# Moving one of two low-half subtractions of an attention step from DVE to POOL

## The chip, the core and the metric

One core of a Trainium2 chip runs the whole program: TensorE (PE), VectorE (DVE), ScalarE (ACT), GpSimd (POOL), the SyncE queue (SP) and the DMA engines. The metric is the device time of one execution in microseconds; three executions of the kernel before took 445.82, 446.0 and 447.37 us.

## The reference

Input x is 16 sequences of 128 tokens with 256 numbers, the context has the same shape. Everything is float32.

```
x = x + tanh(g_xattn) * retention(layernorm(x), ctx, ctx)
x = x + tanh(g_ffn)   * moe(layernorm(x))

retention(Q, K, V): 16 heads of 16; q, k rotated and scaled (xpos);
    scores = (q @ k.T) * decay_mask;  out = scores @ v

moe(x): logits = x @ router_w (8 experts); softmax; top 2, weights renormalised
    h = gelu(x @ w1[e] + b1[e])           256 -> 1024
    out = sum over the two chosen of weight * (h @ w2[e] + b2[e])
```

## The kernel before

**Stages.** An attention stage walks over the 16 sequences, one step (`step`, n = 0 to 15, with some work of n + 2, n - 1 and n - 2 pipelined into it) for each. Then come the routing, and an expert stage over tiles of 128 or 256 rows.

**Weights in two halves.** The expert weights are used as a bf16 high half plus a bf16 low half. While the attention stage runs, SP loads them, half an expert per step (L390 to L399), into one large buffer, and they are split in chunks of 1024 columns: ACT writes the high half (`split_high`, L545: a cast) and DVE the low half (`split_low`, L690: raw minus high half, 128x1024). 24 of the 32 chunks are split in the 16 steps, three per pair: `split_here` (L308) gives an even step two chunks, an odd step one. The other eight follow after the loop and in the first two expert tiles. A chunk's parts are written where the raw data of the chunk two before it lay (`BEHIND` = 2), so the cast of chunk q waits for the low half of q - 2.

**Order within a step.** Each engine has its own order, written out by hand, and semaphores between them.
- DVE: residual and statistics (L680, L640, L632), mask of one score bank (L686), k rotation (L650, L651, L656), second layer norm x2n (L703), q rotation (L660, L663, L669), low half or halves of weights (L692), low half of x2n (L709), low half of q (L673).
- ACT: three score copies (L556), x2T, kT and qT copies (L559, L562, L564), high half of the first chunk (L549), high half of k (L573), high half of the second chunk in an even step (L549), outT (L580), high half of x2n (L583), high half of q (L586).
- POOL: three causal selects on the score copies (L465), the inverse root (L457 and the power in L459, which x2n waits for), low half of k (L477).
- TensorE: scores, transposes, the router's matmuls and scores times values (L975), whose operands are the selected scores.

Steps 0, 1, 14 and 15 are written out apart from the loop; the low half of k for sequence n + 2 ends with step 13. Queues run in order: what an engine waits for holds everything behind it.

Of the kernel before, what the change touches and what calls it, by code (L numbers as in the profile page):

```python
# [19 lines left out]
ALU = mybir.AluOpType  # L20
# [30 lines left out]
CHUNKS = E * 4  # L51
# [55 lines left out]
def build(nc, x, ctx, gates, router_w, w1, b1, w2, b2, const, const_b, out):  # L107
    with ExitStack() as stack:
# [6 lines left out]
        def sem(name):  # L115
            return stack.enter_context(nc.semaphore(name))
# [151 lines left out]
        x1_out, x2_out = sem2("x1_out"), sem2("x2_out")  # L268
        x2n_ok, x2hi_ok, x2lo_ok = sem("x2n_ok"), sem("x2hi_ok"), sem("x2lo_ok")
        x2T_made, x2T_ok, logit_made, logit_ok = sem("x2T_made"), sem("x2T_ok"), sem("logit_made"), sem("logit_ok")  # L270
        whi_ok, wlo_ok = sem("whi_ok"), sem("wlo_ok")
        route_step, chosen_ok, rank_made = sem("route_step"), sem("chosen_ok"), sem("rank_made")
        gap_ok, ratio_ok = sem("gap_ok"), sem("ratio_ok")
        lanes_ok, lane_hot_ok, tile_eq_ok = sem("lanes_ok"), sem("lane_hot_ok"), sem("tile_eq_ok")
# [12 lines left out]
        def over_sequences(step):  # L287
            def run(eng):
                for n in range(-2, 2):
                    step(0, n)  # L290
                with eng.Fori(0, B // SLOTS - 1) as i:
                    for n in range(2, 2 + SLOTS):
                        step(i, n)
                for n in range(B - 2, B + 2):
                    step(0, n)
            return run
# [7 lines left out]
        def half_num(i, n):  # L304

            return SLOTS // 2 * i + n // 2
# [135 lines left out]
        def _(pool):  # L442
# [25 lines left out]
            def step(i, n):  # L468
                if real(i, n):
                    for j in range(1, 4):  # L470
                        select(i, n, j)
                if real(i, n + 2) or real(i, n - 1):
                    inverse_roots(i, n)
                if real(i, n + 2):

                    pool.wait_ge(khi_ok, num(i, n + 3))
                    pool.tensor_tensor(ksplit[:, :, 1::2, :], twice(krot), ksplit[:, :, 0::2, :],  # L477
                                       ALU.subtract).then_inc(k_ok, 1)
            over_sequences(step)(pool)

            def own_columns(tile, now, table_of_rows, signal):
# [56 lines left out]
        @block.scalar  # L538
        def _(act):
            act.wait_ge(gates_in, 16)  # L540
            nc.scalar.activation(gate[:, :], gate[:, :], ACT.Tanh).then_inc(gates_ready, 1)
            act.wait_ge(halves_in, 16)
            nc.scalar.copy(cstb[:, :], halves[:, :]).then_inc(halves_ok, 1)

            def split_high(q):  # L545

                if not isinstance(q, int) or q >= BEHIND:
                    act.wait_ge(wlo_ok, q - BEHIND + 1)
                nc.scalar.copy(part_chunk(q, 0), raw_chunk(q)).then_inc(whi_ok, 1)  # L549

            def step(i, n):
                if real(i, n):
                    for j in range(1, 4):

                        act.wait_ge(score_made, 4 * num(i, n) + j)
                        nc.scalar.copy(smask[j], sc_ps[j][:, :]).then_inc(copied, 1)  # L556
                if real(i, n - 2):
                    act.wait_ge(x2T_made, num(i, n - 1))
                    nc.scalar.copy(x2T[:, :, :], r_ps[:, 0:D]).then_inc(x2T_ok, 1)  # L559
                if real(i, n + 1):  # L560
                    act.wait_ge(kT_made, num(i, n + 2))
                    nc.scalar.copy(kT[:, :, :], kT_ps[:, 0:8 * P]).then_inc(kT_ok, 1)  # L562
                    act.wait_ge(qT_made, num(i, n + 2))
                    nc.scalar.copy(qT[:, :, :], qT_ps[:, 0:8 * P]).then_inc(qT_ok, 1)  # L564
                if real(i, n):
                    act.wait_ge(raw_in[n % 2], 16 * (half_num(i, n) + 1))
                    if real(i, n - 1):
                        act.wait_ge(raw_in[(n - 1) % 2], 16 * (half_num(i, n - 1) + 1))
                    split_high(split_here(i, n)[0])
                if real(i, n + 2):  # L570

                    act.wait_ge(krot_ok, num(i, n + 3))
                    nc.scalar.copy(ksplit[:, :, 0::2, :], twice(krot)).then_inc(khi_ok, 1)  # L573
                if real(i, n):
                    for q in split_here(i, n)[1:]:
                        split_high(q)
                    act.wait_ge(outT_made, num(i, n + 1))
                    if real(i, n - 1):
                        act.wait_ge(out_made, num(i, n))
                    nc.scalar.copy(outT[:, :], outT_ps[:, :]).then_inc(outT_ok, 1)  # L580
                if real(i, n - 1):
                    act.wait_ge(x2n_ok, num(i, n))
                    nc.scalar.copy(x2split[(n - 1) % SLOTS][:, 0:D], x2n[:, :]).then_inc(x2hi_ok, 1)  # L583
                if real(i, n + 2):
                    act.wait_ge(qrot_ok, num(i, n + 3))
                    nc.scalar.copy(qsplit[:, :, 0:2, :], twice(qrot)).then_inc(qhi_ok, 1)  # L586

            over_sequences(step)(act)

            act.wait_ge(gap_ok, 1)  # L590
            nc.scalar.activation(ratio[:, :], gap[:, :], ACT.Exp).then_inc(ratio_ok, 1)

            act.wait_ge(raw_in[0], 16 * B // 2)
            act.wait_ge(raw_in[1], 16 * B // 2)
            for q in range(IN_LOOP, CHUNKS - 4):
                split_high(q)

            act.wait_ge(experts_ok, 1)

            def step_c(tile):  # L600
                t, one = tile[0], tile[3]
                n = P if one else ROWS
                e = act.value_load(tile_expert[0:1, bass.ds(t, 1)], min_val=0, max_val=E - 1)
                for pair in range(4):
                    act.wait_ge(h_made, 4 * t + pair + 1)
                    if tile_exists(shift(tile, -1)):
                        act.wait_ge(glo_ok, 4 * t + pair - 3)
                    for c in (2 * pair, 2 * pair + 1):
                        last = nc.scalar.activation(act32[:, c * ROWS:c * ROWS + n],  # L609
                                                    h_ps[pair][:, c % 2 * ROWS:c % 2 * ROWS + n],  # L610
                                                    ACT.Gelu, bias=b1c[:, bass.ds(e * HC + c, 1)])
                    last.then_inc(gelu_ok, 1)
                if isinstance(t, int) and t < 2:
                    for q in (CHUNKS - 4 + 2 * t, CHUNKS - 3 + 2 * t):
                        split_high(q)

            over_tiles(act, step_c)


        @block.vector  # L620
        def _(dve):
# [91 lines left out]
            def step(i, n):  # L713
                if real(i, n - 1):
                    first_residual(i, n - 1)
                    stats_second(i, n - 1)
                if real(i, n + 2):
                    stats_first(i, n + 2)
                if real(i, n):
                    mask_bank_0(i, n)  # L720
                if real(i, n + 2):
                    rotary_k_terms(i, n + 2)
                if real(i, n - 1):
                    moments_second(i, n - 1)
                if real(i, n + 2):
                    moments_first(i, n + 2)
                    rotary_k(i, n + 2)
                if real(i, n - 2):
                    keep_logits(i, n - 2)
                if real(i, n - 1):  # L730
                    normalise_second(i, n - 1)
                if real(i, n + 2):
                    rotary_q_terms(i, n + 2)
                    rotary_q(i, n + 2)
                if real(i, n):
                    for q in split_here(i, n):
                        split_low(q)
                if real(i, n - 1):
                    low_second(i, n - 1)
                if real(i, n + 2):  # L740
                    low_q(i, n + 2)
# [190 lines left out]
        def _(pe):  # L932
# [173 lines left out]
                return pe.value_load(tile_expert[0:1, bass.ds(tile[0], 1)], min_val=0, max_val=E - 1)  # L1106

            pe.wait_ge(experts_ok, 1)
            pe.wait_ge(wlo_ok, CHUNKS - 4)
            start = (0, 0, 0, False)  # L1110
            transpose_rows(start)
            e = known[key(start)] = load_expert(start)
# [3 lines left out]
            def step_c(tile):  # L1116
                follower = shift(tile, 1)
                e = known.pop(key(tile)) if key(tile) in known else load_expert(tile)
                if tile_exists(follower):
                    next_e = known[key(follower)] = load_expert(follower)  # L1120
                    if isinstance(tile[0], int) and tile[0] == 1:
                        pe.wait_ge(wlo_ok, CHUNKS)
                    hidden(follower, next_e)
                if tile_exists(shift(tile, 2)):
                    transpose_rows(shift(tile, 2))
                output(tile, e)
# [28 lines left out]
```

## Time and profile before

| | |
|---|---|
| median of 3 runs | 446.0 us |
| profiled execution | 449.1 us, span 447.4 |
| DVE busy in the span | 315.2 us (70%) |
| POOL busy | 205.1 us (46%) |
| ACT busy | 198.6 us (44%) |
| PE busy | 361.4 us (81%) |
| attention stage | to about 165 us of the span |

Rows of a timeline give the start, the duration (both us from the span's start), the engine, the line of the kernel, the operation, what it writes and reads, and how many instructions were merged into the row; in brackets stands how long the engine was idle ahead of it and what ended that.

### The profile page before, as it was taken

What the parts mean: (1) busy time and instruction counts of PE and PEld (TensorE: products, weight loads), DVE (VectorE), ACT (ScalarE), POOL (GpSimd) and SP (SyncE); (2) the same over time, 40 slices, a digit from 0 to 9 for tenths busy, and PEclk for the clock granted to TensorE, in tenths of its full rate; (3) what the DMA queues carried; (4) which work ended last, traced back from release to release, by engine and by line L of the source; (5) the groups of instructions that cost most, each with busy time, mean ns of one, the idle gap of its engine ahead of it and who ended that gap; (6) DMA issues with size and microseconds to landing.
All of it is one profiled execution on the core that took longest, in us unless ns stands there. A gap on an engine that the chain in (4) does not pass through costs nothing.

```text
span 447.4 us, 10831 instructions
## 1 busy us (share of the span) xinstructions
PE 361.4 (81%) x3197; PEld 279.3 (62%) x3198; DVE 315.2 (70%) x702; ACT 198.6 (44%) x390; POOL 205.1 (46%) x243
## 2 busy tenths in 40 slices
PE   0478778787767972655899999999999999999980
PEld 0456556566656751654777777777777777677750
DVE  1899999899999867971986666666666666566650
ACT  1688677776867842012732222222222234233420
POOL 0564554544554430335235555555555444643431
PEclk9975556555565555555999999999999999999995
DMA  7425454454445420022013322222322322313211
GB/s 229 151 104 170 142 155 162 157 208 150 155 152 152 171 91 12 0 94 72 26 16 53 53 47 47 47 47 47 52 53 47 48 38 37 48 37 44 35 20 23
DMA packets 28365, 37.92 MB, mean 85 GB/s; under 512 B 3152, under 2 KB 24784, under 8 KB 28208
## 3 DMA queue, kind: packets, MB, share of 16 engines
q1 hardware_dynamic: 20848, 27.32, 18.8%
q0 software_dynamic: 7488, 10.23, 14.4%
q8 instruction: 16, 0.26, 0.2%
q14 instruction: 13, 0.11, 0.1%
HBM read 28.10 MB, written 9.44 MB: 84 GB/s over the span
## 4 chain that ended last, share of the span: by engine, by line
PE 54%; DVE 25%; issue 7%; POOL 5%; DMA 4%; ACT 2%; DVEq 1%; POOLq 1%; SPq 1%; ACTq 0%
PE bank L1068 23%; PE bank L1093 22%; DVE weights L692 4%; DVE x2n L703 4%; DVE kq L673 3%; PE bank L1039 3%; POOL rstd L459 2%; PE bank L1053 2%; DMA seq_in<-normed_rows,gather_now 2%; DVE x2split L709 2%; DMA b1c<-b_in 1%; DVE seq_in L680 1%; DVE rotary L663 1%; DVE rotary L660 1%; DVE rotary L650 1%
## 5 line engine op out<-in xcount | busy, mean ns | idle before, releaser
L609 ACT ACTIVATE raw<-bank,b1c 128x256 f32<-128x256 f32 (+1 forms) x192 | 72.9, 430 | 142.0 <-PE bank L1068 141.5
L1068 PE MATMUL bank<-rotary,weights 128*128 128x256 bf16 (+1 forms) x1152 | 116.2, 256 | 2.8 <-DVE rotary L873 2.1
L1068 PEld LDWEIGHTS bank<-rotary,weights 128*128 x1152 | 99.4, 98 | 19.9 <-issue 4.4
L530 POOL DMA_INDIRECT out_rows<-context,scatter_now x39 | 63.1, 1618 | 83.3 <-DVE context L913 73.8
L945 PE MATMUL bank<-cstb,kq 128*128 128x128 bf16 x256 | 31.5, 301 | 40.0 <-DVE kq L673 25.5
L465 POOL TENSOR_SCALAR_AFFINE_SELECT masked<-masked 128x512 f32<-128x512 f32 x48 | 43.3, 931 | 38.3 <-ACT masked L556 38.2
L492 POOL DMA_INDIRECT seq_in<-normed_rows,gather_now x39 | 46.3, 1186 | 26.6 <-POOL gather_now L484 20.9
L903 DVE TENSOR_TENSOR context<-bank,raw 128x256 f32<-128x256 f32 x39 | 15.2, 421 | 61.1 <-PE bank L1093 61.1
L1093 PE MATMUL bank<-weights,kq 128*128 x320 | 54.0, 326 | 0.0
L945 PEld LDWEIGHTS bank<-cstb,kq 128*128 128x128 bf16 x256 | 25.8, 138 | 44.0 <-issue 42.4
L1093 PE MATMUL bank<-weights,masked 128*128 x304 | 51.4, 326 | 0.0
L549 ACT CAST weights<-weights (+1 forms) x32 | 33.1, 1047 | 23.6 <-DVE weights L692 23.5
L1093 PEld LDWEIGHTS bank<-weights,kq 128*128 128x128 bf16 x320 | 30.6, 98 | 19.5
L1093 PEld LDWEIGHTS bank<-weights,masked 128*128 128x128 bf16 x304 | 29.1, 98 | 18.5
L692 DVE TENSOR_TENSOR weights<-weights (+1 forms) x32 | 39.0, 1246 | 0.2
L975 PE MATMUL bank<-masked,context 128*32 128x128 f32 x512 | 31.0, 421 | 1.2 <-DVE masked L686 0.7
L892 DVE TENSOR_TENSOR kq<-raw,kq 128x512 bf16<-128x512 f32 (+1 forms) x48 | 29.1, 606 | 1.7
L892 DVE TENSOR_TENSOR masked<-raw,masked 128x512 bf16<-128x512 f32 (+1 forms) x48 | 28.0, 582 | 1.6
L964 PE MATMUL bank<-kq 64*128 64x128 bf16 x256 | 24.6, 299 | 1.2 <-ACT kq L564 1.2
L703 DVE TENSOR_SCALAR x2n<-seq_in,moments,rstd 128x256 f32<-128x256 f32 x16 | 17.4, 1087 | 11.6 <-POOL rstd L459 11.6
L890 DVE CAST kq<-raw 128x512 bf16<-128x512 f32 (+1 forms) x48 | 18.7, 390 | 9.2 <-ACT raw L609 8.2
L457 POOL TENSOR_SCALAR veps<-moments 128x2 f32<-128x2 f32 (+1 forms) x19 | 4.6, 241 | 44.7 <-DVE moments L636 39.0
(123 smaller groups left out, 527.1 us busy)
## 6 DMA issues: line engine op xcount, KB each, us to landing
weights<-w_in SPq DMA_DIRECT2D x16, 1024.0 KB, 5.5
seq_in<-x_in SPq DMA_DIRECT2D x16, 128.0 KB, 2.1
context<-ctx_in SPq DMA_DIRECT2D x16, 128.0 KB, 2.1
out_rows<-seq_in SPq DMA_DIRECT2D x16, 128.0 KB, 1.7
normed_rows<-x2split SPq DMA_DIRECT2D x16, 128.0 KB, 1.7
raw<-b_in_ SPq DMA_DIRECT2D x1, 1024.0 KB, 4.7
cst<-const_in_ SPq DMA_DIRECT2D x1, 716.5 KB, 5.4
seq_in<-normed_rows,gather_now POOLq DMA_INDIRECT x39, 3.2
```

Of the source, the lines that this page charges most:

```text
L465: pool.affine_select(out=smask[j], in_=smask[j], compare_op=ALU.is_ge, fill=0.0, base=0, pattern=[[0, 4], [1, P]], channel_multiplier=-1). ...
L492: pool.indirect_dma_start(out=rows_in[par][:, half, :], out_offset=None, in_=normed_dram, in_offset=bass.IndirectOffsetOnAxis(ap=gather_no ...
L530: pool.indirect_dma_start(out=out, out_offset=bass.IndirectOffsetOnAxis(ap=scatter_now[tile[2]][:, half:half + 1], axis=0), in_=yout[side] ...
L549: nc.scalar.copy(part_chunk(q, 0), raw_chunk(q)).then_inc(whi_ok, 1)
L609: last = nc.scalar.activation(act32[:, c * ROWS:c * ROWS + n], h_ps[pair][:, c % 2 * ROWS:c % 2 * ROWS + n], ACT.Gelu, bias=b1c[:, bass.ds ...
L692: nc.vector.tensor_tensor(part_chunk(q, 1), raw_chunk(q), part_chunk(q, 0), ALU.subtract).then_inc(wlo_ok, 1)
L703: nc.vector.tensor_scalar(x2n[:, :], xin[n % SLOTS], mean2[:, 0:1], rstd[:, (n + 3) % SLOTS, 1:2], ALU.subtract, ALU.mult).then_inc(x2n_ok, 1)
L892: nc.vector.tensor_tensor(glo[par][:, c, 0:n], piece, ghi[par][:, c, 0:n], ALU.subtract).then_inc(glo_ok, 1)
L945: last = nc.tensor.transpose(to[:, g * P:(g + 1) * P], source[:, 2 * g:2 * g + 2, :, :].rearrange("p h s d -> p (h s d)"), identity_b)
L975: last = nc.tensor.matmul(outT_ps[column:column + 32, at * P:(at + 1) * P], context[:, n % SLOTS, h * HD:h * HD + 32], smask[h // 8 * 2 + ...
L1068: last = nc.tensor.matmul(h_ps[c // 2][:, c % 2 * ROWS:c % 2 * ROWS + rows], weights[:, bass.ds(e * (8 * CHUNK) + d * 2 * CHUNK + c // 2 * ...
L1093: last = nc.tensor.matmul(y_ps[side][:, 0:columns], (glo if low else ghi)[par][:, c, rows], weights[:, bass.ds(base, columns)], start=(c = ...
```

## The change

In each even step the second chunk's low half is taken out of DVE's order. POOL computes it, with the same subtraction, at the end of its step: behind the low half of k, and after a wait for ACT's high half of that chunk. Its completion is counted by a semaphore of its own, `wlo_pool_ok`; `wlo_ok` counts DVE's alone, so ACT's waits (`room_for`) and TensorE's ahead of the expert stage name the one or the other. The chunks after the loop stay on DVE.

```diff
+                if real(i, n) and n % 2 == 0:
+                    q = split_here(i, n)[1]
+                    own(pool, whi_ok, q + 1)
+                    pool.tensor_tensor(part_chunk(q, 1), raw_chunk(q), part_chunk(q, 0),
+                                       ALU.subtract).then_inc(wlo_pool_ok, 1)
...
             def split_high(q):
-                if not isinstance(q, int) or q >= BEHIND:
-                    act.wait_ge(wlo_ok, q - BEHIND + 1)
                 nc.scalar.copy(part_chunk(q, 0), raw_chunk(q)).then_inc(whi_ok, 1)
+
+            def room_for(i, n, which):
+                m = half_num(i, n)
+                if which == 0:
+                    if real(i, n - 2):
+                        act.wait_ge(wlo_pool_ok, m)
+                elif which == 1:
+                    if real(i, n - 2):
+                        act.wait_ge(wlo_ok, 2 * m)
+                else:
+                    act.wait_ge(wlo_ok, 2 * m + 1)
...
+                    room_for(i, n, 0 if n % 2 == 0 else 2)
                     split_high(split_here(i, n)[0])
...
                     for q in split_here(i, n)[1:]:
+                        room_for(i, n, 1)
                         split_high(q)
...
                 if real(i, n):
-                    for q in split_here(i, n):
-                        split_low(q)
+                    split_low(split_here(i, n)[0])
...
-            pe.wait_ge(wlo_ok, CHUNKS - 4)
+            pe.wait_ge(wlo_ok, B + 4)
+            pe.wait_ge(wlo_pool_ok, B // 2)
```

## Rows read from the trace of the kernel before

**Rows 1.** Stretch: its us; busy PE, PEld, DVE, ACT, POOL; PEclk, DMA share, GB/s
```profile
31.00:147.00 116.00, 91.31 (x904) 72.73 (x896) 104.66 (x210) 86.29 (x140) 59.45 (x73) 0.53 0.51 164
```

**Rows 2.** List of waits, 31 to 147 us: total us, times, longest
```profile
DVE x2n L703 <- POOL rstd L459: 10.1, 12, 0.9
```

**Rows 3.** Timeline of POOL: the power of three steps in a row
```profile
59.15 0.71 POOL L459 TENSOR_TENSOR rstd<-veps,minus_half 128x2 f32<-128x2 f32 x1
...
69.54 0.71 POOL L459 TENSOR_TENSOR rstd<-veps,minus_half 128x2 f32<-128x2 f32 x1
...
78.36 0.71 POOL L459 TENSOR_TENSOR rstd<-veps,minus_half 128x2 f32<-128x2 f32 x1
```

**Rows 4.** Timeline of an even step, 59.6 to 67 us: POOL, ACT and DVE
```profile
59.65 1.05 ACT L549 CAST weights<-weights  x1
...
59.83 1.16 POOL L477 TENSOR_TENSOR kq<-rotary,kq 128x512 bf16<-128x512 f32 x1
...
59.90 1.24 DVE L703 TENSOR_SCALAR x2n<-seq_in,moments,rstd 128x256 f32<-128x256 f32 x1 [0.83 <-POOL rstd L459]
61.06 0.47 DVE L660 SCALAR_TENSOR_TENSOR rotary<-seq_in,moments,cst 128x256 f32<-128x256 f32 x1
...
61.96 0.42 DVE L669 TENSOR_TENSOR rotary<-rotary 128x256 f32<-128x256 f32 x1
62.30 2.35 DVE L692 TENSOR_TENSOR weights<-weights  x2
...
63.66 1.51 POOL L465 TENSOR_SCALAR_AFFINE_SELECT masked<-masked 128x512 f32<-128x512 f32 x1 [2.67 <-ACT masked L556]
...
64.57 0.86 DVE L709 TENSOR_TENSOR x2split<-x2n,x2split 128x256 bf16<-128x256 f32 x1
...
65.12 0.81 POOL L465 TENSOR_SCALAR_AFFINE_SELECT masked<-masked 128x512 f32<-128x512 f32 x1
...
65.36 1.11 DVE L673 TENSOR_TENSOR kq<-rotary,kq 128x512 bf16<-128x512 f32 x1
```

**Rows 5.** Timeline of DVE in the odd step after it
```profile
72.70 1.22 DVE L692 TENSOR_TENSOR weights<-weights  x1
73.83 0.42 DVE L709 TENSOR_TENSOR x2split<-x2n,x2split 128x256 bf16<-128x256 f32 x1
74.17 1.13 DVE L673 TENSOR_TENSOR kq<-rotary,kq 128x512 bf16<-128x512 f32 x1
```

**Rows 6.** Timeline of step 0 and the step before: DVE, POOL, ACT
```profile
14.66 0.69 DVE L673 TENSOR_TENSOR kq<-rotary,kq 128x512 bf16<-128x512 f32 x1 [0.68 <-ACT kq L586]
...
23.91 1.90 POOL L477 TENSOR_TENSOR kq<-rotary,kq 128x512 bf16<-128x512 f32 x1 [0.69 <-ACT kq L573]
...
24.81 2.08 DVE L692 TENSOR_TENSOR weights<-weights 128x1024 bf16<-128x1024 f32 x1
...
25.14 0.64 ACT L586 CAST kq<-rotary 128x512 bf16<-128x512 f32 x1
...
26.81 1.12 DVE L673 TENSOR_TENSOR kq<-rotary,kq 128x512 bf16<-128x512 f32 x1
```

**Rows 7.** Timeline of the routing: a DVE instruction and POOL's L499 beside it
```profile
181.39 0.33 DVE L841 TENSOR_TENSOR masked<-masked,cst 128x160 f32<-128x160 f32 x1
...
181.44 0.59 POOL L499 TENSOR_TENSOR masked<-masked,weight 128x160 f32<-128x160 f32 x1 [14.78 <-DVE masked L836]
```

**Rows 8.** Timeline of step 14 and the start of step 15: DVE, POOL, PE
```profile
155.43 2.36 DVE L692 TENSOR_TENSOR weights<-weights 128x1024 bf16<-128x1024 f32 x2
...
157.75 2.04 POOL L465 TENSOR_SCALAR_AFFINE_SELECT masked<-masked 128x512 f32<-128x512 f32 x3 [2.92 <-ACT masked L556]
...
160.60 1.72 PE L975 MATMUL bank<-masked,context 128*32 128x128 f32 x28
```

**Rows 9.** Timeline at the start: POOL's power and DVE's L663
```profile
11.90 0.66 POOL L459 TENSOR_TENSOR rstd<-veps,minus_half 128x1 f32<-128x1 f32 x1
...
12.04 0.48 DVE L663 SCALAR_TENSOR_TENSOR rotary<-seq_in,moments,cst 128x256 f32<-128x256 f32 x1
```

More of the change, by code:

```diff
@@ L270, in build @@
         x2T_made, x2T_ok, logit_made, logit_ok = sem("x2T_made"), sem("x2T_ok"), sem("logit_made"), sem("logit_ok")
-        whi_ok, wlo_ok = sem("whi_ok"), sem("wlo_ok")
+        whi_ok, wlo_ok, wlo_pool_ok = sem("whi_ok"), sem("wlo_ok"), sem("wlo_pool_ok")
         route_step, chosen_ok, rank_made = sem("route_step"), sem("chosen_ok"), sem("rank_made")
@@ L595, in _ @@
             for q in range(IN_LOOP, CHUNKS - 4):
+                if q == IN_LOOP:
+                    act.wait_ge(wlo_pool_ok, B // 2)
+                act.wait_ge(wlo_ok, B + max(0, q - IN_LOOP - 1))
                 split_high(q)
@@ L614, in step_c @@
                     for q in (CHUNKS - 4 + 2 * t, CHUNKS - 3 + 2 * t):
+                        act.wait_ge(wlo_ok, B + q - IN_LOOP - 1)
                         split_high(q)
@@ L1121, in step_c @@
                     if isinstance(tile[0], int) and tile[0] == 1:
-                        pe.wait_ge(wlo_ok, CHUNKS)
+                        pe.wait_ge(wlo_ok, B + 8)
                     hidden(follower, next_e)
```

## Prediction, made before the changed kernel was run

> **What bounds the kernel now.** The edit touches the attention stage alone, so I first read the table of busy time by stretch for its regular part, 31 to 147 us [rows 1]: DVE is busy 104.66 of 116.00 us, ACT 86.29, POOL 59.45, and TensorE works at a granted 0.53. The reader should see that DVE has hardly any slack. The list of waits says what the rest is [rows 2]: 12 times, 10.1 us in all, DVE's x2n instruction (L703) waits for POOL's power (L459). The chain of waits runs through DVE's instructions and, once per step, through POOL's two small ones, so the period of a step can be read from the starts of L459 [rows 3]: 59.15, 69.54, 78.36. An even step (two splits) takes 10.39 us, an odd one (one split) 8.82. The difference, 1.57, is what the second split costs today. There are six such regular even steps (2, 4, ..., 12); steps 0 and 14 differ at the edges.
>
> The timeline of one even step, POOL beside DVE, shows why 1.57 and not the 1.13 between two L692 starts [rows 4]. The two engines take turns at something, a whole instruction at a time:
> - POOL's k low half, L477, runs 59.83 to 60.99. DVE's x2n, issued at 59.90, ends only at 61.14. At the start of the stage a DVE low half issued at 24.81 takes 2.08 instead of 1.22 and ends at 26.89 because L477 runs until 25.81 [rows 6]. Since 26.89 - 1.22 = 25.67, the turn passes 0.14 before the end of POOL's record.
> - POOL's first select is issued at 63.66, while the second L692 runs to 64.65; it takes 1.51. DVE's L709, issued 64.57, then takes 0.86 where it takes 0.42 in the odd step [rows 5]; L673 takes 1.11 where it takes 0.69 with nothing beside it [rows 6]. So a waiting engine gets the next turn, whichever it is, about 0.14 before the record ahead ends.
>
> **The change part by part.**
>
> *Removed from DVE.* One L692 in each even step. In regular steps DVE, from L669 onward, then looks like the odd step: one L692, no select beside it (the selects follow ACT's copies, which follow L586, which follows L669, in both kinds of step), L709 at 0.42. Worth 10.39 - 8.82 = 1.57 [rows 3].
>
> *Added to POOL.* One 128x1024 subtraction behind L477. POOL has no such row. The nearest has the same operand types and half the columns: L477, 1.16 for 512 [rows 4]. L499 does 160 columns in 0.59, but it is issued at 181.44 while DVE's L841 runs to 181.72 [rows 7]; by the passing rule above it starts at about 181.58, so it is 0.45 of its own. The line through (160, 0.45) and (512, 1.16) has 2.02 ns per column and gives 1.16 + 512 x 0.00202 = 2.19. The bounds: 0.59 taken at its face gives a line of 1.62 ns and 1.99; twice L477 gives 2.32. I take 2.2.
>
> The Trainium skill (GPSIMD Engine Reference, section 3.1) gives 4497 ns for a two-input GpSimd add of 2048 fp32 columns; half of it, an estimate, is 2.25, and the sum below would be 449.5 by it. No run here shows that size.
>
> *Where it lies.* POOL asks at about 60.95, as L477 ends; ACT's second high half, which it reads, ends at 60.70 [rows 4], so the new wait is met. x2n has the turn then and gives it up at 61.14 - 0.14 = 61.00. POOL takes it for 2.2 us, to 63.20, and passes it at 63.06. DVE's next three, L660, L663 and L669, all read two SBUF tensors; L660, issued 61.06, would effectively start at 63.06. DVE thus loses 2.00 (2.2 - 0.20). Should L660 slip in first, POOL gets the next turn and L663 waits as long: the same loss. POOL's selects come some two us later than before, with L669, so they are not pushed further.
>
> Per regular even step: +2.00 - 1.57 = +0.43; six of them: +2.6. Bounds: 1.99 gives 1.79 - 1.57 = +0.22, so +1.3; 2.32 gives +0.55, so +3.3.
>
> *Step 0.* L477 is late there (23.91 to 25.81), so the new instruction asks at about 25.77. DVE's L673 waits for ACT's L586, which ends at 25.78, so it is issued at about 25.81: POOL is just ahead. 25.77 + 2.2 = 27.97, passed at 27.83; L673 needs 0.69 and ends at 28.52 instead of 27.93 [rows 6]: +0.59. If L673 wins this race by a hair it ends at 26.50, and POOL's instruction falls beside DVE instructions that read PSUM or one tensor (L680 to L686): -1.4 at best. I take +0.6.
>
> *Step 14.* There is no L477; DVE's first L692 passes the turn at about 156.5, POOL has it until 158.7, and the last three selects, 2.04 in all from 157.75, end at about 160.6. Their reader on TensorE starts at 160.60, behind the router's matmuls [rows 8]; 0 to +0.1. I take 0: TensorE is what is late there, and the removed L692 had been hidden too.
>
> *Waits.* ACT's split of one wait into three asks for results that are 3 us old or older: the odd step's cast, at about 68.6, now wants the first L692 (63.5 before, about 65.5 after); POOL's result of step n is wanted a pair of steps, some 19 us, later. Behind these on ACT stand the k high half and so L477 and x2n, so a late one would cost its lateness in full; with 3 us in hand I cost them at nothing. TensorE's two waits before the FFN are met some 40 us early. SP issues nothing new, and its loads follow x2n and x1 as before. On POOL the wait for the high half has the next step's selects behind it, which need not start before 65.5.
>
> Sum: +2.6 + 0.6 + 0 = +3.2 us. Against the profiled execution, 447.4 of span and 449.1 in all, that is 452.3. That execution lies 3.1 above the median of 446.0 of the runs; the added microseconds are the same in both, so the forecast is 446.0 + 3.2 = 449.2, its own range 447.7 (lower bound, step 0 at +0.4) to 450.1 (upper bound, step 0 at +0.7, step 14 at +0.1).
>
> **Rivals.**
>
> *A. The scalar_tensor_tensors don't wait.* Every wait shown above is of a tensor_tensor or of x2n; no row has L660 or L663 beside a long POOL instruction. For this rival: L663 took its usual 0.48 while POOL's power ran, 12.04 within 11.90 to 12.56 [rows 9]. Against it: the power reads two SBUF numbers or fewer per partition, so it may hold the turn only for a moment, and L660 and L663 have the same two SBUF inputs as the instructions that do wait. Then L660 and L663 run underneath and L669, which started at 61.96, starts at 63.06: +1.10 - 1.57 = -0.47, six times -2.8, with step 0 -2.2: 443.8, faster. It decides once more than 0.43 of the 0.90 between L660 and L669 lies underneath.
>
> The Trainium skill (SBUF — State Buffer, Who interferes with whom) says that any DVE instruction with two SBUF inputs contends with a GpSimd instruction that reads SBUF, and that the later one blocks fully. By that rule this rival falls and the sum stays as it is; it also speaks against the change altogether, as no row here does for these two lines.
>
> *B. DVE keeps its turn and POOL waits.* If POOL were let in only when DVE leaves the port to itself (L680 to L686, 66.4 to 68.2), the removal would be nearly free: -1.57 six times, less about 0.4 each for what sticks out, gives -7: 439. Against: in [rows 4] the select got in between two queued DVE instructions.
>
> *C. POOL is much slower on long rows.* If 1024 columns took 3.0, each step would lose 3.0 - 0.20 - 1.57 = 1.23: 7.4, with 1.4 in step 0 and 0.8 in step 14 9.6: 455.6. For it only that no row of this size exists; against it the line through two sizes.
>
> *D. No difference.* POOL at 1.99 and step 0's race won by DVE: +1.3 - 1.4, 445.9. It decides at 1.77, below which a regular step loses nothing.
>
> **How the numbers follow.** Less than 0.5% (2.2 us) is what a measurement of this kernel can't tell from no change. Forecast, POOL's turn of 1.99 to 2.32 in full: 0.66, of which 0.55 lies above +2.2 us (turns of about 2.05 and up) and 0.11 below. A: 0.13 (on the edge; 0.10 faster, 0.03 same). B: 0.06. C: 0.06. D: 0.09. So faster 0.10 + 0.06 = 0.16, same 0.11 + 0.03 + 0.09 = 0.23, slower 0.55 + 0.06 = 0.61. The range holds the forecast's, D and A and leaves out B and C: 443.5 to 451.5.
>
> **What would show it.** In the changed trace, in regular even steps: a new POOL row of about 2.2 us right behind L477; L660 (or L663) at about 2.4 instead of 0.47; a single DVE low half; L709 at 0.42; the starts of L459 10.82 apart, odd steps still 8.82. Rival A shows as L660 and L663 at 0.47 and L669 long; B as a POOL row of 4 us or more; C as a POOL row near 3. The forecast is wrong if the even step comes out at or under 10.39.

## The result: slower by about four microseconds

The changed kernel took 450.28 us (median of 5 runs, 449.56 to 450.39) where the kernel before took 446.01 beside it: ratio 1.008, 95% interval 1.0059 to 1.0101. Measured a second time on another occasion it was 450.11 against 446.65, ratio 1.0086, interval 1.0065 to 1.0106. The forecast was 449.2, with 447.7 to 450.1 for its own case and 443.5 to 451.5 in all; both medians stand at the upper end of its own case, the first 0.2 above it.

The timeline of the changed kernel, a regular even step and the powers around it; it answers to [rows 3] and [rows 4]. L482 is the moved subtraction, L725 x2n, L682, L685 and L691 the q rotation, L714 DVE's low half, L731 that of x2n, L695 that of q:

```profile
57.81 0.71 POOL L459 TENSOR_TENSOR rstd<-veps,minus_half 128x2 f32<-128x2 f32 x1
...
58.49 1.16 POOL L477 TENSOR_TENSOR kq<-rotary,kq 128x512 bf16<-128x512 f32 x1
...
58.55 1.25 DVE L725 TENSOR_SCALAR x2n<-seq_in,moments,rstd 128x256 f32<-128x256 f32 x1 [0.83 <-POOL rstd L459]
...
59.72 2.43 DVE L682 SCALAR_TENSOR_TENSOR rotary<-seq_in,moments,cst 128x256 f32<-128x256 f32 x1
...
59.74 2.13 POOL L482 TENSOR_TENSOR weights<-weights  x1
...
62.07 0.47 DVE L685 SCALAR_TENSOR_TENSOR rotary<-seq_in,moments,cst 128x256 f32<-128x256 f32 x1
62.58 0.42 DVE L691 TENSOR_TENSOR rotary<-rotary 128x256 f32<-128x256 f32 x1
62.92 1.22 DVE L714 TENSOR_TENSOR weights<-weights  x1
64.06 0.42 DVE L731 TENSOR_TENSOR x2split<-x2n,x2split 128x256 bf16<-128x256 f32 x1
...
64.39 1.13 DVE L695 TENSOR_TENSOR kq<-rotary,kq 128x512 bf16<-128x512 f32 x1
...
68.59 0.72 POOL L459 TENSOR_TENSOR rstd<-veps,minus_half 128x2 f32<-128x2 f32 x1
...
77.45 0.71 POOL L459 TENSOR_TENSOR rstd<-veps,minus_half 128x2 f32<-128x2 f32 x1
```

What to see: L682 was 0.47 us [rows 4] and is 2.43. Its record begins 0.02 before POOL's, and still it waits: L685 follows it only at 62.07, behind POOL's end at 61.87 and not behind 0.47 us of work. So in these rows a DVE record starts before the instruction gets to its data, and the wait nowhere appears as idle time. In the busy table of the regular stretch DVE is even busy for longer than in [rows 1], though a record of 1.22 us per even step was taken from it:

```profile
29.80:147.30 117.50, 90.91 (x896) 72.44 (x890) 106.60 (x204) 85.98 (x140) 65.58 (x79) 0.53 0.50 160
```

From one power (L459) to the next, worked out from the first profiles of both kernels; the interval of a step begins with that step's own power:

| stretch | before | after | difference | forecast |
|---|---|---|---|---|
| step 0 | 8.45 | 8.96 | +0.51 | +0.6 |
| step 2 | 10.48 | 10.31 | -0.17 | +0.43 |
| steps 4, 6, 8, 10, 12, mean | 10.41 | 10.80 | +0.39 each | +0.43 each |
| odd steps 1 to 11 (six), mean | 8.82 | 8.85 | +0.03 each | 0 |
| the last three intervals (steps 13 to 15) | 19.60 | 18.92 | see below | 0 to +0.1 |

Step 0 (answers to [rows 6]) and step 14 with the last matmuls (to [rows 8]) in the changed kernel:

```profile
24.05 2.12 POOL L482 TENSOR_TENSOR weights<-weights 128x1024 bf16<-128x1024 f32 x1
24.09 2.63 DVE L695 TENSOR_TENSOR kq<-rotary,kq 128x512 bf16<-128x512 f32 x1 [1.03 <-ACT kq L604]
...
157.26 2.16 POOL L482 TENSOR_TENSOR weights<-weights 128x1024 bf16<-128x1024 f32 x1 [1.65 <-ACT weights L553]
...
157.94 1.76 DVE L731 TENSOR_TENSOR x2split<-x2n,x2split 128x256 bf16<-128x256 f32 x1 [0.51 <-ACT x2split L601]
...
159.38 1.99 POOL L465 TENSOR_SCALAR_AFFINE_SELECT masked<-masked 128x512 f32<-128x512 f32 x3
...
161.52 1.10 PE L996 MATMUL bank<-masked,context 128*32 128x128 f32 x32 [0.81 <-POOL masked L465]
```

POOL wins the race in step 0 by 0.04 us, as worked out. In step 14 DVE's low half of x2n (L731) takes 1.76 beside POOL's subtraction; in the kernel before it took its usual 0.42:

```profile
157.70 0.42 DVE L709 TENSOR_TENSOR x2split<-x2n,x2split 128x256 bf16<-128x256 f32 x1
```

At the end the matmuls of scores times values now wait 0.81 for POOL's selects, but take 1.10 and not 1.94. Whether the change has to do with that was the first thing to find out.

### The profile page after: what moved, and what is told of

Its sections match the earlier page's. It is cut to its first block, busy times and chain, and to the rows that moved or that the text cites. A ratio compares the mean times of both kernels' runs of the same rounds, so it can differ in the third digit from the quotient of the medians.

```text
span 447.8 us, 10865 instructions
## 1 busy us (share of the span) xinstructions
PE 359.6 (80%) x3197; PEld 278.5 (62%) x3198; DVE 316.4 (71%) x694; ACT 198.8 (44%) x390; POOL 214.9 (48%) x251
## 4 chain that ended last, share of the span: by engine, by line
PE 51%; DVE 27%; issue 7%; POOL 5%; DMA 3%; ACT 3%; DVEq 1%; POOLq 1%; SPq 1%; ACTq 0%
PE bank L1089 23%; PE bank L1114 22%; DVE rotary L682 4%; DVE kq L695 4%; DVE x2n L725 4%; PE bank L1060 3%; DVE weights L714 3%; POOL rstd L459 2%; PE bank L1074 2%; DMA seq_in<-normed_rows,gather_now 2%; DVE seq_in L702 1%; DVE rotary L685 1%; DVE rotary L672 1%; DVE rotary L673 1%; DVE x2split L731 1%
## 5 line engine op out<-in xcount | busy, mean ns | idle before, releaser
L465 POOL TENSOR_SCALAR_AFFINE_SELECT masked<-masked 128x512 f32<-128x512 f32 x48 | 36.8, 793 | 33.8 <-ACT masked L572 33.7
L996 PE MATMUL bank<-masked,context 128*32 128x128 f32 x512 | 30.1, 411 | 2.4 <-POOL masked L465 1.4
L714 DVE TENSOR_TENSOR weights<-weights 128x1024 bf16<-128x1024 f32 (+1 forms) x24 | 29.0, 1223 | 0.1
L725 DVE TENSOR_SCALAR x2n<-seq_in,moments,rstd 128x256 f32<-128x256 f32 x16 | 17.4, 1085 | 12.7 <-POOL rstd L459 12.7
L985 PE MATMUL bank<-kq 64*128 64x128 bf16 x256 | 24.8, 301 | 1.2 <-ACT kq L580 1.2
L996 PEld LDWEIGHTS bank<-masked,context 128*32 128x32 f32 x512 | 22.2, 164 | 4.9 <-DVE masked L708 1.8
```

Of the source, the lines that this page charges most:

```text
L465: pool.affine_select(out=smask[j], in_=smask[j], compare_op=ALU.is_ge, fill=0.0, base=0, pattern=[[0, 4], [1, P]], channel_multiplier=-1). ...
L714: nc.vector.tensor_tensor(part_chunk(q, 1), raw_chunk(q), part_chunk(q, 0), ALU.subtract).then_inc(wlo_ok, 1)
L725: nc.vector.tensor_scalar(x2n[:, :], xin[n % SLOTS], mean2[:, 0:1], rstd[:, (n + 3) % SLOTS, 1:2], ALU.subtract, ALU.mult).then_inc(x2n_ok, 1)
L996: last = nc.tensor.matmul(outT_ps[column:column + 32, at * P:(at + 1) * P], context[:, n % SLOTS, h * HD:h * HD + 32], smask[h // 8 * 2 + ...
```

## The experiments

In the code, `real(i, n)` asks whether there is a sequence n; `...` stands for lines left out.

**The same two kernels once more.** No edit.

> The changed kernel once more, beside the kernel before. Shared-turn theory (POOL's reading instruction keeps DVE's two-SBUF-input instructions out for its length): 449.5 to 450.5 us, regular even steps 10.8 from power to power, odd 8.85. The last step's score-times-value matmuls took 1.10 us in the changed kernel's first profile and 1.94 in the kernel before's; if that is TensorE's clock and not the change, another profile shows either value, whatever the kernel. If it is the change, this one shows 1.10 again.

> The kernel before once more, for a second profile of it: 446 us, even steps 10.39 to 10.48, odd 8.82. It tells how much of the start (9.66 us to DVE's first instruction) and of the end of the attention stage varies from one execution to another; the first profile of the changed kernel began 1.72 us earlier.

The timed result repeats (450.11, above). The second profile of each kernel has the same intervals in all steps to within 0.01 us, except the last ones. The last score-times-value matmuls, kernel before and then the changed one:

```profile
157.89 1.08 PE L975 MATMUL bank<-masked,context 128*32 128x128 f32 x32 [0.20 <-POOL masked L465]
```

```profile
161.42 1.87 PE L996 MATMUL bank<-masked,context 128*32 128x128 f32 x32 [1.16 <-POOL masked L465]
```

So the short matmuls are not the change's: now the kernel before has them. The stretches around them show the granted clock, first the kernel before's first profile (160 to 162 us), then its second:

```profile
160.00:162.00 2.00, 2.00 (x32) 1.88 (x35) 1.29 (x3) 0.54 (x1) 0.68 (x2) 0.50 0.02 4
```

```profile
157.00:159.00 2.00, 1.69 (x36) 1.36 (x36) 1.07 (x4) 0.97 (x2) 1.55 (x4) 1.00 0.38 127
```

These are TensorE's two levels, 1.2 and 2.4 GHz. The changed kernel has both within its last steps; its first profile, 159.03 to 161.03 and 163.03 to 165.03 us:

```profile
159.03:161.03 2.00, 1.21 (x9) 0.78 (x7) 1.97 (x4) 1.66 (x3) 2.00 (x4) 1.00 0.21 72
163.03:165.03 2.00, 1.54 (x6) 1.14 (x6) 1.72 (x4) 0.67 (x3) 0.00 (x0) 0.50 0.00 0
```

Its second profile shows the same, 1.00 from 159 to 161 and 0.51 from 163 to 165. So no profile of the one kernel has the clock of one of the other throughout. The last three intervals are 19.60 and 17.77 in the kernel before, 19.69 and 18.92 in the changed one; paired by the length of the matmuls, the change costs the end of the stage +0.1 (1.94 and 1.87) or +1.15 (1.08 and 1.10). Of the 1.15, 0.3 lies behind the start of these matmuls, where TensorE's next four (L1006, L985 before) took 1.12 at a clock of 0.50 for 0.66 at 1.00. The start varies as well: DVE's first instruction came at 9.66 us in the first profile of the kernel before, and at 7.59 to 7.94 in the three others of these two kernels; that is most of the 3.1 us by which that execution lay over the median.

**The waits without the move.** DVE does the subtraction again. The new semaphore and the new waits of ACT and TensorE stay; POOL's wait for the high half goes to DVE with the subtraction.

```diff
-                if real(i, n) and n % 2 == 0:          (POOL)
-                    ...
...
+                if real(i, n) and n % 2 == 0:          (DVE, behind split_low)
+                    q = split_here(i, n)[1]
+                    dve.wait_ge(whi_ok, q + 1)
+                    nc.vector.tensor_tensor(part_chunk(q, 1), raw_chunk(q), part_chunk(q, 0),
+                                            ALU.subtract).then_inc(wlo_pool_ok, 1)
```

> The changed kernel with the moved subtraction back on DVE, and all its new waits and the second semaphore kept. Shared-turn theory: no loss is left, 445.5 to 446.6 us, even steps 10.4. Rival theory (the loss comes from the new waits on ACT and their order): stays at 449 to 450.5.

446.23 us against 446.65, ratio 0.9996 (0.9982 to 1.001); the regular even steps 10.38 to 10.44 again, odd ones 8.82. The waits cost nothing clear of the noise (the row of POOL's L482 above has no idle time ahead of it, so its own wait was met too); the loss is in the move.

**POOL's instruction without the gain, in two lengths.** The kernel before, with a subtraction added on POOL that nobody needs.

```diff
+        spare = sb("spare", [P, CHUNK], BF16)
...
+                if real(i, n) and n % 2 == 0:
+                    pool.tensor_tensor(spare[:, :], cst[:, 0:CHUNK], cst[:, 0:CHUNK], ALU.subtract)
```

> The kernel before, all its work in place, plus in each even step a POOL subtraction of 1024 columns of the constant table into a spare tile, behind the low half of k; nothing reads or waits for it. Shared-turn theory: it costs its length less 0.2 in each even step and nothing is gained back: 10.4 + 1.95 = 12.3 per regular even step, in all +12 to +15, 458 to 461 us. Rival theory (the loss of the change lies in the waits, or in what waits for the moved result): nothing waits here, so 446 to 447.

> As the run with the extra POOL subtraction of 1024 columns (which took 459.3), with 512 columns. If the loss is the instruction's length less 0.2: 1.16 - 0.2 = about 0.95 per even step where 1024 columns cost 1.63, even steps 11.2 to 11.4, 452.5 to 454.5 us. If the loss were one lost turn whatever its length: the same 12.0 and 459.

459.29 us, ratio 1.0291 (1.0265 to 1.0316), and 452.79, ratio 1.0131 (1.0101 to 1.0162). Even steps go from 10.39 to 12.02, and to 11.17 with half the columns. POOL's row and the DVE row that waits for it, 1024 columns and then 512:

```profile
61.86 1.94 POOL L481 TENSOR_TENSOR spare<-cst 128x1024 bf16<-128x1024 f32 x1
...
61.97 2.11 DVE L663 SCALAR_TENSOR_TENSOR rotary<-seq_in,moments,cst 128x256 f32<-128x256 f32 x1
```

```profile
60.52 1.08 POOL L481 TENSOR_TENSOR spare<-cst 128x512 bf16<-128x512 f32 x1
...
60.63 1.25 DVE L663 SCALAR_TENSOR_TENSOR rotary<-seq_in,moments,cst 128x256 f32<-128x256 f32 x1
```

Nothing waits for these results, and 1.63 and 0.78 us per step are lost: POOL's own 1.94 and 1.08, less 0.3. The loss goes with the length of the instruction.

**A POOL instruction that only writes.** In place of the extra subtraction a memset of the same length; in the second run it waits for x2n.

```diff
+                if real(i, n) and n % 2 == 0:
+                    if real(i, n - 1) and real(i, n + 1):      (second run only)
+                        own(pool, x2n_ok, num(i, n))
+                    pool.memset(raw[:, 0:2400], 0.0)
```

> The kernel before, all its work in place, plus in each even step, behind the low half of k, a POOL memset of 2400 float32 columns of a buffer that is free in the attention stage: by the two memsets of the trace (256 columns 0.31 us, 64 columns 0.15) about 2.1 us, as long as the moved subtraction, but it reads nothing from SBUF. If what DVE waits for is POOL's reading of SBUF: even steps stay at 10.4, 446 to 447 us. Rival (POOL being busy, or any POOL access to SBUF, holds DVE or the next step up): 12.0 to 12.4 per even step as in the run with the extra subtraction, about 459.

That expectation missed: 460.39 us, ratio 1.0306 (1.0272 to 1.0339). The rows show that the wait is another one. First the regular even step, then step 0:

```profile
59.97 3.28 DVE L705 TENSOR_SCALAR x2n<-seq_in,moments,rstd 128x256 f32<-128x256 f32 x1 [0.83 <-POOL rstd L459]
...
61.00 2.10 POOL L480 MEMSET raw<- 128x2400 f32 x1
63.16 0.47 DVE L662 SCALAR_TENSOR_TENSOR rotary<-seq_in,moments,cst 128x256 f32<-128x256 f32 x1
```

```profile
23.95 2.10 POOL L480 MEMSET raw<- 128x2400 f32 x1
...
25.02 0.68 DVE L675 TENSOR_TENSOR kq<-rotary,kq 128x512 bf16<-128x512 f32 x1
```

x2n, a tensor_scalar with one SBUF input, stood waiting for L477 since 59.97; the memset was issued at 61.00, a microsecond later, and went first: x2n ended at 63.25, behind it. In step 0, where there is no x2n, DVE's two-input subtraction ran in the middle of a memset in its plain 0.68. Hence the second run:

> The kernel before plus the same POOL memset of 2400 columns in each even step as before, but behind a wait for DVE's x2n. In the run without that wait the memset overtook x2n, which had waited for the low half of k and then took 3.28 us, and the kernel took 460.4. Now x2n is through, and only DVE instructions with two SBUF inputs stand beside the memset. If these wait for POOL's reading alone: even steps 10.4 to 10.6, 446 to 447 us. Rival (any POOL instruction of 2.1 us at this place costs DVE as much): even steps 12.2 to 12.4, 458 to 460.

446.62 us, ratio 1.0004 (0.9984 to 1.0023), even steps 10.39 to 10.47:

```profile
58.48 0.47 DVE L664 SCALAR_TENSOR_TENSOR rotary<-seq_in,moments,cst 128x256 f32<-128x256 f32 x1
...
58.68 2.10 POOL L482 MEMSET raw<- 128x2400 f32 x1 [0.27 <-DVE x2n L707]
58.88 0.48 DVE L667 SCALAR_TENSOR_TENSOR rotary<-seq_in,moments,cst 128x256 f32<-128x256 f32 x1
...
59.39 0.42 DVE L673 TENSOR_TENSOR rotary<-rotary 128x256 f32<-128x256 f32 x1
...
59.73 1.22 DVE L696 TENSOR_TENSOR weights<-weights  x1
```

2.1 us of POOL in the very place of the moved subtraction, and DVE's instructions run through it at their usual length. In the run with the extra subtraction POOL's instruction stands beside the same q rotation, and there L663 took 2.11. So these instructions with two SBUF inputs are not held up by POOL's being busy or writing, but by its reading of SBUF. That does not go for every DVE instruction: x2n was held up by the memset.

**The same move to another place.** POOL's subtraction behind the next step's first select and DVE's low half of q.

```diff
                     for j in range(1, 4):
                         select(i, n, j)
+                        if j == 1 and n % 2 == 1:
+                            q = split_here(i, n)[0] - 1
+                            if real(i, n + 1):
+                                own(pool, q_ok, num(i, n + 2))
+                            pool.tensor_tensor(part_chunk(q, 1), raw_chunk(q), part_chunk(q, 0),
+                                               ALU.subtract).then_inc(wlo_pool_ok, 1)
...
-                if real(i, n) and n % 2 == 0:
-                    ...
```

> The changed kernel with POOL's subtraction moved: out of the even step's end to the odd step after it, behind the first select and a wait for DVE's low half of q, so that it begins where DVE goes on to five instructions that read PSUM or one SBUF tensor (1.8 us). Shared-turn theory: most of the instruction falls where DVE doesn't want the port, even steps fall to 8.9, odd ones rise to 9.3 to 9.9 (the other two selects come later and collide with the k rotation): 440 to 444 us, faster than the kernel before. Rival (moving the work to POOL costs the same wherever it stands): 449 to 451.

448.86 us, ratio 1.0051 (1.0033 to 1.007): worse than before, not the 440 to 444 expected, and a little better than the change (1.0086, 1.0065 to 1.0106; the intervals just overlap). The steps fell less than thought, from 10.80 to 10.24 to 10.45 (this place lies in the same interval between two powers):

```profile
63.85 2.12 POOL L476 TENSOR_TENSOR weights<-weights  x1 [0.94 <-DVE kq L695]
...
65.15 1.11 DVE L672 TENSOR_TENSOR rotary<-context,cst 128x256 f32<-128x256 f32 x1
...
66.18 0.85 DVE L673 TENSOR_TENSOR rotary<-context,cst 128x256 f32<-128x256 f32 x1
...
67.11 0.69 DVE L678 TENSOR_TENSOR rotary<-rotary 128x256 f32<-128x256 f32 x1
```

1.3 us of POOL's 2.1 are now free, but it starts 0.4 after L695 ends, runs into the k rotation (L672: 1.11 for 0.42), and the two selects behind it hold up L673 and L678 (0.42 to 0.85, 0.39 to 0.69). That is 1.4 of the 1.57 that the removal is worth. Step 2 (10.79, before 10.48) and the last intervals (20.8) more than eat what is left.

**Fewer low halves in the stage.** The kernel before; one chunk in steps 2, 6, 10 and 14, and four more behind the stage.

```diff
-IN_LOOP = B * 3 // 2
+IN_LOOP = 20
...
-            first = 6 * i + 3 * (n // 2)
-            return (first, first + 1) if n % 2 == 0 else (first + 2,)
+            first = 5 * i + 5 * (n // 4) + n % 4
+            return (first, first + 1) if n % 4 == 0 else (first + 1,)
```

> The kernel before with nothing on POOL: steps 2, 6, 10 and 14 split one chunk and not two, so 20 chunks are split in the attention stage and four more by ACT and DVE after it, ahead of the experts, where DVE stands idle before the first gathered rows. If a second split in a regular step is worth 1.57 us: three of them, -4.7, and 0 to +1 given back ahead of the experts (POOL's index copies wait for DVE's subtractions there): 441.3 to 442.5 us. If only its own 1.13 is worth anything: -3.4, 442.6 to 443.6. If the four cost as much later: 446.

444.24 us, ratio 0.9935 (0.991 to 0.996). Steps 2, 6 and 10 fell from 10.48, 10.44, 10.45 to 8.90, 8.86, 8.88: 1.58, 1.58 and 1.57, the term of the prediction. The total missed what was expected (441.3 to 442.5): 1.9 us came back ahead of the experts (from the rank table's first matmul to the first transposes 24.41, before 22.47):

```profile
199.65 1.22 DVE L692 TENSOR_TENSOR weights<-weights 128x1024 bf16<-128x1024 f32 x1
...
200.97 1.01 PE L1053 MATMUL bank<-cstb,seq_in 128*128 128x128 bf16 x8 [10.50 <-DVE weights L692]
```

TensorE's transposes wait for the last low half, which they don't read. In two more runs TensorE's wait stands behind its first transposes, and two of the later low halves (three in the second run) are put where DVE waits for the rank table's matmuls:

```diff
+            for q in range(IN_LOOP, IN_LOOP + 2):       (3 in the second run)
+                split_low(q)
             dve.wait_ge(hot_used, HOTS)
...
-            pe.wait_ge(wlo_ok, CHUNKS - 4)
             start = (0, 0, 0, False)
             transpose_rows(start)
+            pe.wait_ge(wlo_ok, CHUNKS - 4)
```

> As the run with 20 chunks in the attention stage (444.2: its three dropped second splits gave 4.7 us, and 1.9 came back ahead of the experts because TensorE waited there for the last low half), with two of the later low halves put where DVE waits 3 us for the rank table's matmuls, and TensorE's wait for the low halves moved behind its first transposes. If the 1.9 were that wait: nothing or at most 0.5 is given back, 441 to 442. If they were POOL's delayed gathers: 443 to 444.3.

441.31 us, ratio 0.9895 (0.987 to 0.992). The transposes come with the gathered rows, as in the kernel before, and all 4.7 us stay. The kernel before, then this run:

```profile
205.20 1.01 PE L1053 MATMUL bank<-cstb,seq_in 128*128 128x128 bf16 x8 [8.56 <-DMA seq_in<-normed_rows,gather_now]
```

```profile
198.80 1.01 PE L1055 MATMUL bank<-cstb,seq_in 128*128 128x128 bf16 x8 [8.49 <-DMA seq_in<-normed_rows,gather_now]
```

Since the kernel before waits there for the rows and not for a low half, TensorE's moved wait gains nothing by itself.

The second run drops the second chunk from every step (IN_LOOP = 16, `split_here` gives `num(i, n)`):

> One chunk in every step, 16 in the attention stage, 12 after it, three of these in DVE's 3 us gap. The six regular second splits are worth 6 x 1.57 = 9.4, that of step 0 about 1.4, that of step 14 nothing; nine low halves, 10.3 us, then stand between the index copies and the first tile's rows, about 1 to 2.6 more than DVE has free there. 436.5 to 439 us. If a second split is worth only its own 1.13 in each step: 439 to 441.

438.74 us, ratio 0.9831 (0.9808 to 0.9854), 1.7% faster than the kernel before and the fastest of all tried. Its steps are 8.81 to 8.92 throughout, and step 0 is 6.87 (8.45 before).

## Why the prediction was right

*What DVE loses.* POOL's instruction took 2.13 (2.2 forecast, bounds 1.99 and 2.32), and L682 waited 2.43 - 0.47 = 1.96 (2.00 forecast). That it is the turn at the SBUF reads is shown from three sides: the waits alone cost nothing, a reading instruction alone costs its length less 0.3, a writing one of the same length costs nothing once x2n is through.

*What DVE gains.* 1.57 per regular second split: three times 1.57 or 1.58 when it was dropped without a replacement.

*Net.* +0.39 in five regular steps for +0.43. Step 2 was the exception, -0.17: there the first select comes just behind L695, which so keeps its 0.68, where in the other steps it takes 1.13 (why the select comes later there stays open):

```profile
45.20 0.68 DVE L695 TENSOR_TENSOR kq<-rotary,kq 128x512 bf16<-128x512 f32 x1
45.41 0.98 POOL L465 TENSOR_SCALAR_AFFINE_SELECT masked<-masked 128x512 f32<-128x512 f32 x1 [2.80 <-ACT masked L572]
```

*Step 0* was right, race included (+0.51 for +0.6).

*Step 14* was mis-sized, and what the prediction overlooked there is a wait of the kind that it had found everywhere else. Behind POOL's subtraction it looked at the selects alone, and it took the cost as 0, because "TensorE is what is late there". But DVE's low half of x2n, with two SBUF inputs, falls beside POOL's subtraction: 1.76 for 0.42, and the interval of step 14 is 6.68 in both profiles of the changed kernel, where it was 5.93 and 5.90. The selects are late too. Counted from the power of step 14, the last score-times-value matmuls start at 6.49 in both profiles of the changed kernel, and wait there for the selects (0.81, 1.16). In the kernel before they start at 6.35 in the one profile, where TensorE was busy until then at a clock of 0.50, and at 5.70 in the other, at 1.00, after a wait of 0.20 for the selects. So TensorE is what is late only in the profile that the prediction was read from, without the change. Beside that profile the change costs these matmuls 0.14, beside the other 0.79.

*Odd steps* were put at nothing and took 0.03 more each, 0.18 in the six. With the subtraction back on DVE they are 8.82 again. In the traces the delay gathers in hundredths between the q rotation and the first residual (L702); its cause stays open.

Summed up: 0.51 - 0.17 + 1.94 + 0.18 = 2.5, and 0.1 to 1.15 at the end, 2.6 to 3.6 us. The second timing gives 3.8 (2.9 to 4.7). About a microsecond stays open: from the first transposes to the end of the last matmul the expert stage was 0.1 to 0.7 longer in the changed kernel's two profiles (229.45 and 229.97 for 229.36 and 229.25), with two executions too few to tell it from chance. That the total came out within 1.1 us of the forecast is in part luck: step 2 came out 0.6 below its forecast and made up for some of what the end of the stage and the odd steps took on top.

*The rivals.* A is refuted by L682's 2.43, B by POOL's 2.13 (it never had to wait for a free stretch), C by the same number, D by step 0 and the length together.

The rule of the Trainium skill that was cited against rival A (SBUF — State Buffer, Who interferes with whom) holds here in both halves: two SBUF inputs on DVE collide with a GpSimd instruction that reads SBUF (2.43 for 0.47), and not with one that only writes it (0.47, 0.48, 0.42 and 1.22 beside the memset). Its sentence that whichever is issued first gets the pair, said there of DVE's two-port modes, does not fit x2n, which was issued at 59.97 and passed by the memset of 61.00; in which mode x2n ran no run here shows.

## What to carry to other kernels

Before work is moved from DVE to POOL, ask what each reads. Here a POOL instruction that reads SBUF cost DVE, whose next instructions had two SBUF inputs, its own length less 0.2 to 0.3: 1.13 us on DVE became 2.0 of waiting, and at the one other place tried most of the gain went as well. Look for such waits in durations (an instruction longer than its kind), not in idle time. If the stage's bound is DVE, try to move the work to where DVE stands idle: the same second splits, put behind the stage, and with TensorE's wait for them behind its first transposes, made the kernel 1.7% faster.

## What was not expected

- A waiting DVE instruction can be overtaken. x2n, a tensor_scalar with one SBUF input, waited for POOL's L477 from 59.97 and was passed by a memset that reads nothing; it ended at 63.25.
- TensorE's granted clock at the end of the attention stage differs from one execution of the same kernel to another: 1.00 (2.4 GHz) in one profile of the kernel before and 0.50 (1.2 GHz) in the other, after the same work, with the last 32 matmuls at 1.08 and 1.94 us and the last three intervals 1.8 us apart. Over the whole stage it was granted 0.75 and 0.57, and yet every regular step took the same 10.39 and 8.82: there DVE is the bound.
